# Counting edges beside the projection, and gathering destination scores by edge in a two-layer graph network

### What does this kernel compute?

```python
h = relu(layernorm(x))                       # (50000, 128)
h = (h @ W).reshape(N, 4, 32)
a_src = einsum('nhd,hd->nh', h, att_src)
a_dst = einsum('nhd,hd->nh', h, att_dst)
src, dst = edges + one self loop for every node
e = leaky_relu(a_src[src] + a_dst[dst], 0.2)
ex = exp(e - segment_max(e, dst)[dst])
alpha = ex / (segment_sum(ex, dst)[dst] + 1e-16)
out = segment_sum(h[src] * alpha, dst)
x = x + elu(out + bias)                      # then layer 1 on the new x
```

### Which lines change?

The counting stage is dropped as a stage. Its one-hots and its products run inside the projection, in the same `staged` loops, and its constants are made in the preparation. The scatter to `E0` is gone; GpSimd now gathers `AD` by edge into `ecol`, which stays in SBUF for the edge stage, four tiles at a time, once as many batches of nodes have landed as the table `need` says (read into a register). `AD` is first filled with zeros. The copy of the turned batch moves from VectorE to ScalarE. In the edge stage the gather of tile heads and its loads go, and two scans become copies. The core of the diff:

```diff
 # preparation
+                sp.dma_start(d["AD"].rearrange("(p r) f -> p (r f)", p=P), keep["ecol"][:, :, :].rearrange(
+                    "p r f -> p (r f)")).then_inc(spare_st, 16)
...
+                dve.tensor_scalar(keep["need"][:, :], lasts[:, G::G], 1, None, ALU.add).then_inc(split, 1)
 # projection, SyncE
-                def load_idx(b):
-                    wait(sp, drows_st, b.before(4), 16 * G)
-                    sp.dma_start(idx[b.slot(4)][:, :], rows_of(d["first_idx"], b.at(P), P, 1)).then_inc(idx_ld[b.slot(4)], 16)
                 def store_own(b):
                     wait(sp, drows_done, b)
                     sp.dma_start(parts_of(d["AD"], b.at(ROWS)), drows[b.slot(4)][:, :, :]).then_inc(own_st[b.slot(4)], 16)
-                staged(sp, (0, load), (3, load_idx), (5, store_own))
-                all_landed(sp, own_st, 16)
+                def own_landed(b):
+                    wait(sp, own_st, b, 16)
+                    sp.sem_inc(landed, 1)
+                staged(sp, (0, load), (4, store_own), (5, own_landed))
 # projection, VectorE
+                def one_hot(b):
+                    wait(dve, counted, b.before(4))
+                    for g in range(G):
+                        t = b.at(G, g)
+                        dve.tensor_scalar(hot_part[b.slot(4)][:, g, :], seq[:, 0:Q], part[:, bass.ds(t, 1)], None,
+                                          ALU.is_equal).then_inc(hot_done[0], 1)
+                        dve.tensor_scalar(hot_low[b.slot(4)][:, g, :], seq[:, :], low[:, bass.ds(t, 1)], None,
+                                          ALU.is_equal).then_inc(hot_done[0], 1)
-                staged(dve, (0, moments), (1, scale), (2, turned), (3, products), (4, self_scores))
+                staged(dve, (0, moments), (1, scale), (3, products), (4, self_scores), (0, one_hot))
 # projection, GpSimd
-                        pool.indirect_dma_start(d["E0"][:, :], bass.IndirectOffsetOnAxis(ap=idx[b.slot(4)][:, g:g + 1], axis=0),
-                                                drows[b.slot(4)][:, g, :], None, bounds_check=NP - 1,
-                                                oob_is_err=False).then_inc(drows_st[b.slot(4)], 16)
-                staged(pool, (0, scatter))
+                for n in range(NB):
+                    rows_in = pool.value_load(keep["need"][0:1, n:n + 1], min_val=1, max_val=NB)
+                    pool.wait_ge(landed, rows_in)
+                    pool.sem_inc(turns, 1)
+                    for g in range(G):
+                        t = n * G + g
+                        pool.indirect_dma_start(keep["ecol"][:, t, :], None, d["AD"][:, :], bass.IndirectOffsetOnAxis(
+                            ap=keep["dcol"][:, t:t + 1], axis=0)).then_inc(fetched[n % 4], 16)
 # projection, ScalarE
+                    act.activation(hT[b.slot(2)][:, :], psT[b.slot(2)][:, :], ACT.Copy).then_inc(hT_done[0], 1)
-                staged(act, (0, root), (1, normalise), (3, store))
+                staged(act, (0, root), (1, normalise), (2, turned), (3, store))
 # projection, TensorE
+                def count(b):
+                    for g in range(G):
+                        wait(pe, hot_done, b, 2 * G, 2 * g + 2)
+                        mm = pe.matmul(psC[0:Q, :], hot_part[b.slot(4)][:, g, :], hot_low[b.slot(4)][:, g, :], ...)
-                staged(pe, (0, turn), (1, project))
+                staged(pe, (0, turn), (1, project), (1, count))
 # layer 0's edges
-                        dve.tensor_tensor_scan(to[:, :], same[:, :], psR[0:L, (i + 1) * P:(i + 2) * P], first[:, i, a:a + 1],
-                                               op0=ALU.mult, op1=ALU.add).then_inc(fill_done, 1)
+                        dve.tensor_copy(to[:, :], psR[0:L, (i + 1) * P:(i + 2) * P]).then_inc(fill_done, 1)
-                pool.wait_ge(tile_ld, 16)
-                for i in range(K):
-                    pool.indirect_dma_start(at_tile[:, i, :], None, d["AD"][:, :], ...)
```

More of the change, by code:

```diff
@@ L146, in prepare @@
         goes_on = sb("goes_on", [Q, K, P], BF16)
+        lasts = sb("lasts", [1, NT + 1], I32)
+        part_i, low_i, seq_i = sb("part_i", [P, NT], U32), sb("low_i", [P, NT], U32), sb("seq_i", [P, LOW], I32)
+        spare = sb("spare", [1, P + HEADS])
         w_ld, ones_set, id_set, prod_done = sem("w_ld"), sem("ones_set"), sem("id_set"), sem("prod_done")
@@ L149, in prepare @@
         prep_done, hi_done = sem("prep_done"), sem("hi_done")
-        goes_done, head_set = sem("goes_done"), sem("head_set")
+        goes_done, head_set, split, spare_st = sem("goes_done"), sem("head_set"), sem("split"), sem("spare_st")
         with nc.Block() as block:
@@ L166, in _ @@
                 sp.dma_start(drow[:, :, :], d["dst_rows"].rearrange("(k q) e -> q k e", k=K)).then_inc(w_ld, 16)
+                sp.dma_start(lasts[:, :], d["dst_ends"][0:1, :]).then_inc(w_ld, 16)
+                sp.wait_ge(id_set, 8)
+                sp.dma_start(d["T0"][NP:NP + 1, :], spare[:, :]).then_inc(spare_st, 16)
+                sp.dma_start(d["AD"].rearrange("(p r) f -> p (r f)", p=P), keep["ecol"][:, :, :].rearrange(
+                    "p r f -> p (r f)")).then_inc(spare_st, 16)
                 sp.wait_ge(goes_done, 1)
@@ L170, in _ @@
                 sp.wait_ge(goes_st, 16)
-                sp.wait_ge(w_ld, 16 * 13)
+                sp.wait_ge(spare_st, 32)
+                sp.wait_ge(w_ld, 16 * 14)
             @block.gpsimd
@@ L187, in _ @@
                                    channel_multiplier=-1).then_inc(head_set, 1)
+                pool.memset(keep["ecol"][:, :, :], 0.0).then_inc(id_set, 1)
+                pool.memset(spare[:, 0:P], 0.0).then_inc(id_set, 1)
+                pool.memset(spare[:, P:P + HEADS], 1.0).then_inc(id_set, 1)
+                pool.iota(seq_i[:, :], pattern=[[1, LOW]], base=0, channel_multiplier=0).then_inc(id_set, 1)
                 pool.wait_ge(head_set, 2)
-                pool.wait_ge(id_set, 4)
+                pool.wait_ge(id_set, 8)
             @block.vector
             def _(dve):
-                dve.wait_ge(w_ld, 16 * 13)
+                dve.wait_ge(w_ld, 16 * 14)
+                dve.tensor_scalar(part_i[:, :], keep["dcol"][:, :], LOW.bit_length() - 1, None,
+                                  ALU.logical_shift_right).then_inc(split, 1)
+                dve.tensor_scalar(low_i[:, :], keep["dcol"][:, :], LOW - 1, None, ALU.bitwise_and).then_inc(split, 1)
+                dve.tensor_scalar(lasts[:, :], lasts[:, :], LOW.bit_length() - 1, None,
+                                  ALU.logical_shift_right).then_inc(split, 1)
+                dve.wait_ge(split, 3)
+                dve.tensor_copy(keep["part"][:, :], part_i[:, :]).then_inc(split, 1)
+                dve.tensor_copy(keep["low"][:, :], low_i[:, :]).then_inc(split, 1)
+                dve.tensor_scalar(keep["need"][:, :], lasts[:, G::G], 1, None, ALU.add).then_inc(split, 1)
+                dve.wait_ge(id_set, 8)
+                dve.tensor_copy(keep["seq"][:, :], seq_i[:, :]).then_inc(split, 1)
                 for i in range(2):
@@ L214, in _ @@
                 dve.tensor_tensor(goes_on[:, :, :], drow[:, :, 1:P + 1], drow[:, :, 2:P + 2], ALU.is_equal).then_inc(goes_done, 1)
-                dve.wait_ge(id_set, 4)
                 dve.tensor_reduce(keep["of_tile"][:, :], ident[0:ROWS_0, 0:ROWS_0].rearrange("p (h t) -> p t h", h=HEADS)[:, 0:SB, :],
@@ L218, in _ @@
                 dve.wait_ge(prep_done, ETYPES + 4)
[L221 to L322, removed]
@@ L325, in project_nodes @@
+                dve.wait_ge(split, 7)
 def project_nodes(nc, one, ring, ident, d, keep):
@@ L336, in project_nodes @@
         rstd, nmr = sb(4, "rstd", [P, 2, G]), sb(4, "nmr", [P, 2, G])
-        idx = sb(4, "idx", [P, G], U32)
         ad, drows = sb(4, "ad", [P, G, HEADS]), sb(4, "drows", [P, G, 2 * HEADS])
+        hot_part, hot_low = sb(4, "hot_part", [P, G, Q], BF16), sb(4, "hot_low", [P, G, LOW], BF16)
+        ones, below = sb(1, "ones", [Q, LOW])[0], sb(1, "below", [Q, Q])[0]
+        cnt, upto, firsts, base, none = (sb(1, n, [Q, LOW])[0] for n in ("cnt", "upto", "firsts", "base", "none"))
+        idx0 = sb(1, "idx0", [Q, LOW], U32)[0]
+        part, low, seq = keep["part"], keep["low"], keep["seq"]
         psT = [ctx.enter_context(nc.psum_tensor(f"n0_psT{s}", [P, ROWS], F32)) for s in range(2)]
         psH = [ctx.enter_context(nc.psum_tensor(f"n0_psH{s}", [P, G, 256], F32)) for s in range(2)]
-        x_ld, rows_st, drows_st, idx_ld = (ring("n0_x_ld", 4), ring("n0_rows_st", 4), ring("n0_drows_st", 4),
-                                           ring("n0_idx_ld", 4))
+        psC = ctx.enter_context(nc.psum_tensor("n0_psC", [P, LOW], F32))
+        psD = ctx.enter_context(nc.psum_tensor("n0_psD", [P, 512], F32))
+        x_ld, rows_st, own_st = ring("n0_x_ld", 4), ring("n0_rows_st", 4), ring("n0_own_st", 4)
+        landed, fetched, idx_st = one("n0_landed")[0], ring("n0_fetched", 4), one("n0_idx_st")[0]
```

(136 more changed lines are left out.)

### Where does the old version spend its time?

One profiled execution on the slowest core, in us unless ns is written; L12 is line 12 of the kernel. 1 busy time (PEld: TensorE's weight loads), 2 busy tenths in 40 slices (PEclk: granted clock), 3 DMA queues, 4 the chain that ended last, 5 costly groups with the idle time before them and its releaser, 6 DMA issues. The chain is left out here.

```text
span 3773.7 us, 58429 instructions
## 1 busy us (share of the span) xinstructions
PE 2724.6 (72%) x15606; PEld 2359.9 (63%) x15606; DVE 2775.2 (74%) x7263; ACT 1072.4 (28%) x2327; POOL 2600.1 (69%) x2567
## 2 busy tenths in 40 slices
PE   5766666145655489999999978777777777777774
PEld 2244444123333289999999977667776676677664
DVE  7966666257777599999999957766666677666665
ACT  0043333111111166666666640111111111111111
POOL 0067777677777267777777727777777777777775
PEclk9955566555555599999999999888888888888886
DMA  1044444245555378888888844333333333333331
GB/s 46 4 115 107 110 112 109 51 89 111 113 110 111 108 232 255 255 253 256 256 255 257 255 148 131 99 97 96 97 101 98 98 96 96 98 98 98 100 96 32
DMA packets 536033, 495.52 MB, mean 131 GB/s; under 512 B 159535, under 2 KB 416975, under 8 KB 535746
## 3 DMA queue, kind: packets, MB, share of 16 engines
q1 hardware_dynamic: 292706, 216.76, 20.1%
q0 software_dynamic: 87936, 173.22, 18.4%
q10 hardware_dynamic: 155232, 103.58, 8.8%
HBM read 290.84 MB, written 212.46 MB: 133 GB/s over the span
## 5 line engine op out<-in xcount | busy, mean ns | idle before, releaser
L1412 PE MATMUL e_psK<-WE,e_kTm 128*128 128x128 f32 x6272 | 863.0, 308 | 0.0
L1412 PEld LDWEIGHTS e_psK<-WE,e_kTm 128*128 128x128 f32 x6272 | 856.0, 224 | 3.5 <-issue 0.4
L1008 POOL DMA_INDIRECT n_t<-scratch_T,n_idx x392 | 569.3, 1452 | 227.0 <-issue 160.2
L422 POOL DMA_INDIRECT scratch_E<-n_drows,n_idx x392 | 383.4, 978 | 297.5 <-DVE n_drows L412 186.4
L1074 PE MATMUL n_psQ<-WN_hi,n_hi 128*128 128x384 f32 x1568 | 538.3, 343 | 28.8 <-DVE n_lo L997 26.1
L1215 DVE SCALAR_TENSOR_TENSOR e_kTm<-e_et,e_psT 128x512 f32<-128x512 int32 x784 | 476.6, 677 | 110.2 <-PE e_psT L1402 109.8
L1074 PE MATMUL n_psQ<-WN_hi,n_lo 128*128 128x384 f32 x1568 | 528.2, 337 | 0.0
L1074 PE MATMUL n_psQ<-WN_lo,n_hi 128*128 128x384 f32 x1568 | 528.2, 337 | 0.0
L1186 POOL DMA_INDIRECT e_kv<-scratch_KV,scol x392 | 376.6, 961 | 163.8 <-issue 118.5
L1195 POOL DMA_INDIRECT out<-e_mean,sidx x392 | 389.5, 994 | 134.5 <-issue 109.7
L589 POOL DMA_INDIRECT e_srow<-scratch_HA,scol x392 | 374.9, 956 | 124.9 <-issue 123.1
(11 more groups left out here) (226 smaller groups left out, 4808.5 us busy)
## 6 DMA issues: line engine op xcount, KB each, us to landing
n_x<-in_x SPq DMA_DIRECT2D x196, 256.0 KB
scratch_KV<-n_qkv ACTq DMA_DIRECT2D x98, 512.0 KB
scratch_HA<-n_rows ACTq DMA_DIRECT2D x98, 264.0 KB
scratch_T<-e_out SPq DMA_DIRECT2D x98, 264.0 KB
n_ha<-scratch_HA SPq DMA_DIRECT2D x98, 264.0 KB
n_nt<-in_nt_flat SPq DMA_DIRECT2D x98, 256.0 KB, 3.6
out<-n_x SPq DMA_DIRECT2D x98, 256.0 KB
scratch_QX<-n_x SPq DMA_DIRECT2D x98, 256.0 KB
```

The lines of the kernel that those rows point to most:

```text
L422: pool.indirect_dma_start(d["E0"][:, :], bass.IndirectOffsetOnAxis(ap=idx[b.slot(4)][:, g:g + 1], axis=0), drows[b.slot(4)][:, g, :], None ...
L1008: pool.indirect_dma_start(t0[b.slot(4)][:, g, :], None, d["T0"][:, :], bass.IndirectOffsetOnAxis(ap=idx[b.slot(4)][:, g:g + 1], axis=0)).t ...
L1412: mm = pe.matmul(psK[:, g, :], kTm[n % 2][:, t, g * P:(g + 1) * P], keep["WE"][:, t, :], start=(t == 0), stop=(t == ETYPES - 1))
```

### How fast was the old version?

| | |
|---|---|
| median of 3 runs | 3775.5 us (3773.31 to 3775.84) |
| profiled execution: time, span | 3775.41 us, 3773.7 us |
| busy: TensorE, VectorE, ScalarE, GpSimd | 2724.6, 2775.2, 1072.4, 2600.1 us |
| GpSimd's 392 scatters to `E0` (L422) | 383.4 us busy, 978 ns each; before them idle 297.5 us, of which 110.8 us issue and 186.4 us waiting for scores |
| VectorE's one-hots, 392 by 512 elements (L289) and 98 by 392 (L284) | 111.2 and 54.7 us busy |
| window 23.60 to 230.00 us: TensorE, VectorE busy | 146.34, 188.45 us |
| window 400 to 600 us: TensorE, VectorE, GpSimd busy | 127.64, 135.43, 152.47 us; granted TensorE clock 0.61 |

### What did the forecast say?

A closed load-to-store loop of 7.1 us a batch was to bound the projection, opening the next stage near 738 us, 20 us later; less 9 us of tile heads, about 10 us slower: 3786 us, range 3725 to 3830.

### Faster or slower?

The kernel now needs 2.5% more time.

The changed kernel took 3867.65 us, median of 4 runs (3865.97 to 3868.77), against 3774.4 us before: a ratio of 1.0247, 95% interval 1.0229 to 1.0265. It is 93 us slower; 10 us had been forecast.

What follows compares the result with a forecast made beforehand.

Steps and rivals of the forecast that it cites:

- a store moved one step ahead of a load closes a loop: Projection, SyncE: storing scores at lag 4 in place of 5 ends the prefetch of x, leaving a closed loop.
- the length of the loop: Projection: 2.9 us VectorE, 4.0 us until the waiting statistics and 0.2 us bookkeeping, 7.1 us a batch.
- flight: Projection: time from issue of x's load to the statistics waiting for it, within the 4.0 us after the scores.
- the loop's bookkeeping: Projection: 0.2 us a batch added to the 6.9 us read from the rows.
- the drain: End of the projection: with the last gathers and the barrier about 33 us, next stage opening near 738 us.
- the work that was moved in: Projection: one-hots add about 1.7 us to some 3 us on VectorE; gathers alone would still allow 5.1 us a batch.
- the new gathers cost GpSimd what the scatters did: Projection, GpSimd: gathers cost the same as the 392 scatters at about 1.28 us, 5.1 us a batch of four.
- what was removed: Counting stage (165 us) and tile heads (9 us) go; preparation grows by some 4 us of VectorE work and a store.

### Why was the prediction right in its mechanism and wrong in its size?

**The main cause, as forecast: a store moved one step ahead of a load closes a loop.** SyncE issues its transfers in the order of its program. In the changed kernel it stores the scores of VectorE's step n before it loads x for step n+1, where the kernel before stored the scores of step n-1 there; in each of 93 steps the load left 0.4 to 1.25 us behind that store. The changed kernel took 3867.65 us; with the store put back one step, and with it only the count of landed batches that follows it, it took 3614.45 us, and VectorE's wait for x fell from 271.5 to 5.3 us. The kernel before with that one step taken away took 4076.0 us in place of 3774.1. The direction was right, and the cause is shown from both sides.

**Wrong: the length of the loop.** The prediction summed, for one batch, 2.9 us of VectorE from its statistics to the end of the scores, 4.0 us from there to the statistics that wait for x (0.4 us of SyncE until the load goes out, 3.6 us of flight), and 0.2 us for the loop's bookkeeping: 7.1 us. Measured were 7.82 us over 92 batches; 0.72 x 93 batches is 67 us. In the mean of the 93 steps from the fifth batch on, VectorE took 3.23 us, SyncE 1.00 us and the flight 3.59 us. The flight was sized rightly. Two terms were mis-sized: SyncE's, 1.00 us where 0.4 and the added 0.2 had been allowed, some 36 us in all, and VectorE's, 0.33 us short, some 31 us.

Both came from a step among the first, in which the batches are written out in straight line. There the changed kernel too is close to the forecast: the steps that start at 51.18 and 58.43 us take 7.25 us, VectorE 3.03 us of them, and the load leaves 0.46 us behind the store. In the body of the loop, which each engine goes through for most batches (VectorE from the ninth on, SyncE from the thirteenth), VectorE takes 3.14 to 3.40 us, the store leaves some 0.17 us behind the scores in place of 0.03, and the load 0.70, 1.05, 0.80 or 0.92 us behind the store, in turn. The last batches are written out again, and the step before the last batch is short again, with VectorE at 3.05 us and the load 0.47 us behind the store:

```profile
763.08 0.87 DVE L124 BATCH_NORM_STATS2 n_stats<-n_x 128x6 f32<-128x128 f32 x4 [2.48 <-DMA n_x<-in_x]
...
765.96 0.17 DVE L333 SCALAR_TENSOR_TENSOR n_drows<-n_ad 128x16 f32<-128x16 f32 x1
...
766.16 0.35 SPq L285 DMA_DIRECT2D scratch_AD<-n_drows  x1
...
766.63 0.47 SPq L281 DMA_DIRECT2D n_x<-in_x  x1
```

So the loop body lengthens both terms. What fills the time there, perhaps addresses and counts to wait for that are worked out from the loop's counter, no run shows. The trace of the kernel before had it: in its loop body the load left some 0.6 to 1.1 us behind the store, as here, in place of 0.4 to 0.5 us in its first steps, and VectorE took mostly 3.7 to 4.0 us with the copy, where the step that was read had 3.5:

```profile
239.78 0.37 SPq L363 DMA_DIRECT2D scratch_AD<-n_drows  x1
...
240.88 0.34 SPq L354 DMA_DIRECT2D n_x<-in_x  x1
```

**Wrong: the drain, what is left when the last batch comes up.** From the statistics of the last batch to the next stage 33 us were allowed. Measured were 820.32 - 770.53 = 49.8 us. GpSimd's gathers follow a count of landed batches that SyncE raises five steps late. When the last batch's statistics start, GpSimd still has 29 gathers before it, and at 1.25 us each, after one more wait for SyncE, they last until 810 us; the landing of the last and the barrier add 10. The two misses, 67 and 17 us, account for the 82 us between the forecast of 3786 us and the measurement to within 2 us.

**Right: the work that was moved in does not set the step.** As long as the store stands one step ahead, it costs nothing: with the one-hots and their products made for four batches only, the projection's last batch started at 770.93 us in place of 770.53, and VectorE's wait for x was 431.3 us in place of 271.5, 1.7 us a batch more: the counting lay in that wait. The forecast that the new gathers cost GpSimd what the scatters did also held, 974 ns each against 978.

**Right: what was removed.** With the store put back one step the rest of the change is worth 160 us (3614.45 against 3774.06 us): the 165 us of the counting stage and 8 us of tile heads go, but the preparation grows by 2 us and the projection stage by 13 (542 us in place of 529, as GpSimd's first transfer starts 14 us later in it). The projection then takes 5.08 us a batch, the 5.1 us that GpSimd's transfers had set before; VectorE's work, one-hots included, is about as long (busy for 364.6 of 400 us), so the counting is hidden but little is left over.

### What carries over to other kernels?

When a piece of work moves in an engine's order, write down what that engine issues behind it, and follow each such transfer to its user: if the user's own result releases the piece that moved, the two are a loop, and its length is the flight plus everything between. A buffer ring of four gave no prefetch here, since the order of issue and not the buffers decided when the load went out. Size such a loop from a step in the steady part of the trace, several of them, and not from the first batches that are written out.

### What did the runs show of the hardware?

Gathers and one-hots stretch each other a little. With almost no one-hots beside them the 392 gathers took 944 ns each; with them 974 ns, and the first of each four, which often starts beside the last one-hots of a batch, 1.05 us in the mean. With the store put back one step the gathers follow each other almost without a break, and the large one-hots took 394 ns each in place of 346. The Trainium skill says in "SBUF — State Buffer", section "SBUF: two separate sides", that VectorE in a two-port mode keeps GpSimd from writing the descriptors of its transfers. The trace agrees in that both stretch when they meet, by some 0.12 us a batch on GpSimd; in which mode the one-hots run no run here shows.

Many reads of one row were slow here. Where the counting was left out, the kernel's code makes the later stage gather mostly the padding row: VectorE waited 191.0 us for those rows in place of 25.6, and from the edge stage's first gather to the end the kernel took 3223.9 us in place of 3045.0, with the same number of gathers. No run varies the number of rows alone.
